# Products that nobody reads on TensorE in the prologue and the first three tiles, and ScalarE's table with its first work

## The chip, the cores and the metric

One core of one Trainium2 chip. The metric is the time of one execution in microseconds on the device; of several runs the median counts.

## What is computed

A block of a network on 2048 tokens of 512 features: a layer of fast weights (16 heads of 32 features, chunks of 16 tokens, a state matrix that every chunk reads and rewrites), and a feed-forward layer whose weights are rounded to eight bits. Cut to what matters:

```python
x = L0_attn_x                                   # (1, 2048, 512), float32
x = x + _layernorm(attn(_layernorm(x)))
x = x + _layernorm(ffn(_layernorm(x)))

# attn: q = silu(x @ Wq); k = x @ Wk, normalised by head; v = x @ Wv; beta = 2 sigmoid(x @ Wbeta)
def step(S, inp):                               # one chunk of 16 tokens, all heads
    qi, ki, vi, ei = inp
    kh = einsum('bchd,bhde->bche', ki, S)       # read the state
    kh_hat = (kh - mean(kh)) * rsqrt(var(kh) + EPS)
    gw = (w * kh_hat + b - (vi - ki)) * w
    v_new = (gw - mean(gw) - kh_hat * mean(gw * kh_hat)) * rstd
    A = tril(qi @ ki.T) * eta
    qh = qi @ S - A @ v_new
    o = qi + _ln(qh, w, b)
    S = S - (ki * eta).T @ v_new                # write the state
    return S, o
# then o * sigmoid(x @ Wg1 @ Wg2), a norm by head, @ Wo
# ffn: (silu(x @ gate) * (x @ up)) @ down, 512 -> 1536 -> 512, weights rounded to float8
```

## The kernel before

The kernel is written engine by engine: `build` holds one block for each of SyncE (DMA issues), TensorE, ScalarE, GpSimd and VectorE, and each runs its own list of instructions in order. Semaphores join them; the classes `Steps` and `Each` count the steps of a stage, so that `pe.wait_ge(*prep_v.at("kR", t))` waits until VectorE has made kR of tile t.

Tokens come in 16 tiles of 128 (`t`), a tile in 8 chunks of 16 (`j`). In each engine `timeline(body, prologue)` runs the prologue once and then `body` tile by tile, and in it chunk by chunk. One chunk is a cycle through four engines: TensorE reads the state (`read_state`, lines 535 and 544: kh and the first part of qh), GpSimd takes the power for the norm (`rho`, line 1137), VectorE makes VX (line 1458), TensorE multiplies it up (`write_state`, lines 558 and 566), VectorE adds it to the state (line 1465). Between them stand pieces of other stages at fixed chunks: the projections of the next tile (q at chunk 1, k at chunk 2, v at chunk 4), the gates and the centring product `prep_cen` at chunks 5 and 6 (line 453), Wo of the tile before at chunk 7 (line 583), and, from the fourth tile on, the feed-forward layer of earlier pairs of tiles (lines 607 and 640). In TensorE's body the pieces of a chunk are queued between `read_state` and `write_state`, or behind `write_state`.

In the first four to five tiles the other engines also round the feed-forward weights, one piece of 128 x 512 a chunk (VectorE, ScalarE twice, GpSimd, VectorE: lines 1566, 961, 963, 1225, 1576). `early(n)` is true for tiles 1 to 3: their preparation uses banks of PSUM that the feed-forward layer doesn't need yet, Y and U4 among them. Y[1] takes the transposed keys of the next tile in chunk 5 (`prep_kT`), which VectorE then turns into kR.

Before the tiles comes the prologue. It prepares tile 0 in a chain: x is loaded, VectorE takes its statistics (line 1337), GpSimd the power, ScalarE scales it (line 944), TensorE transposes it (line 433), ScalarE copies it out as xnT (line 803), and TensorE multiplies it by Wk, Wg1, Wbeta, Wv and Wq as these land (line 426). ScalarE squares k (line 1110), VectorE sums it (line 1751), GpSimd takes the root (2.91 us), VectorE makes kn (line 1755), and so on until chunk 0 can begin, near 29 us.

All products have float32 operands. A projection is done in halves: two products, each with 64 columns of weights into its own half of the partitions of a bank. The table of ScalarE's functions is loaded automatically ahead of the first function that the loaded one does not hold.

Of the kernel before, what the change touches and what calls it, by code (L numbers as in the profile page):

```python
# [11 lines left out]
ACT = mybir.ActivationFunctionType  # L12
# [72 lines left out]
def build(nc, x, wq, wk, wv, wo, wbeta, wg1, wg2, norm_w, ln_w, ln_b, gate_w, up_w, down_w,  # L85
# [15 lines left out]
    with ctx:  # L101
# [3 lines left out]
        def sem(name):  # L105
            return ctx.enter_context(nc.semaphore(name))
# [13 lines left out]
        cst = sb("cst", NCONST)  # L120
# [9 lines left out]
        rR, kR = sb("rR", D), sb("kR", D)  # L130
# [52 lines left out]
        s_mask = sem("s_mask")  # L183
        s_zero, s_eps, s_pad = sem("s_zero"), sem("s_eps"), sem("s_pad")
        s_setup, s_wos, s_half, s_late = (sem(n) for n in ("s_setup", "s_wos", "s_half", "s_late"))
        s_early = sem("s_early")
        s_x = sem("s_x")
        s_xr, s_out = ([sem(f"{n}{k}") for k in range(4)] for n in ("s_xr", "s_out"))

# [157 lines left out]
        def early(n):  # L347

            return 1 <= n <= 3
# [62 lines left out]
        def _(pe):  # L412
# [10 lines left out]
            def proj(dst, W, n, blocks=range(KD)):  # L423
                for k in blocks:
                    for lo in HALVES:
                        ins = mm(dst[lo, :], half(xnT, k, lo), W[:, k * n:(k + 1) * n],  # L426
                                 start=(k == 0), stop=(k == KD - 1), skip_group_check=True)
                return ins

            def turn(dst, src, one):  # L430

# [242 lines left out]
            def body(t, s, h):  # L674
                norm, prep, scan, post, tail = live(t)
                if t >= NT:
                    drain(t)
                    return
                o = 1 - s
                ffn = rounds(t, s, h)  # L680
                for j in range(NC):
                    if scan:
                        read_state(t, j, s)

                    if j == 0:
                        for p, r in half_done(t, s, h):
                            ffn_down(p, r, 0)
                            ffn_down(p, r, 1)
                        if prep:
                            prep_xnT(t + 1)  # L690
                        if early(t):
                            prep_gate(t)
                        if t > 0 and early(t + 1):
                            prep_q(t + 1, (0, 1))
                        if 0 in ffn:
                            ffn_g(*ffn[0])
                            ffn_u(*ffn[0], 0)
                    if j == 1:
                        if t == 0:
                            prep_q(1, (0, 1, 2))  # L700
                        elif early(t + 1):
                            prep_q(t + 1, (2, 3))
                        elif prep:
                            prep_q(t + 1)
                        for p, r in left_over(t, s, h):
                            ffn_down(p, r, 0)
                    if j == 2:
                        if s and is_pair(h - 1):
                            pair_xT(h - 1)
                        if prep:  # L710
                            prep_k(t + 1)
                    if j == 3 and 1 in ffn:
                        ffn_g(*ffn[1])
                        ffn_u(*ffn[1], 0)
                    if j == 4 and prep:
                        prep_vv(t + 1, False)
                    if j == 5:
                        if 0 in ffn:
                            ffn_down(*ffn[0], 0)
                            ffn_down(*ffn[0], 1)  # L720
                        if prep:
                            prep_kT(t + 1)
                        if early(t + 1):
                            prep_dT(t + 1)
                            prep_beta(t + 1)
                        if 2 in ffn:
                            ffn_g(*ffn[2])
                    if j == 6:
                        if prep and not early(t + 1):
                            prep_dT(t + 1)  # L730
                        if 2 in ffn:
                            ffn_u(*ffn[2], 0)
                            ffn_u(*ffn[2], 1)
                        if early(t + 1):
                            prep_cen(t + 1)
                        elif prep:
                            prep_gate(t + 1)
                    if j == 7 and post:
                        post_wo(t - 1)
                    if scan:  # L740
                        write_state(t, j, s)

                    if j == 0 and 0 in ffn:
                        ffn_u(*ffn[0], 1)
                    if j == 1:
                        if t == 0:
                            prep_q(1, (3,))
                        for p, r in left_over(t, s, h):
                            ffn_down(p, r, 1)
                    if j == 2 and prep:  # L750
                        prep_qT(t + 1)
                    if j == 3 and 1 in ffn:
                        ffn_u(*ffn[1], 1)
                    if j == 4 and prep:
                        prep_vv(t + 1, True)
                    if j == 5 and prep and not early(t + 1):
                        prep_beta(t + 1)
                    if j == 6 and prep and not early(t + 1):
                        prep_cen(t + 1)
                    if j == 7 and prep:  # L760
                        prep_brow(t + 1)

            def prologue():

                pe.wait_ge(s_const, 16)
                pe.wait_ge(norm_a.sem, norm_a.at("xn", 0))
                turn(PA[0], xn, prep_t.one("xnT"))
                pe.wait_ge(*prep_a.at("xnT", 0))
                pe.wait_ge(s_wk, 16)
                proj(PA[1][:, :], Wk, D).then_inc(*prep_t.one("k"))  # L770
                pe.wait_ge(s_early, 16 * 2)
                gate_in(Y[0])
                proj(Y[0][:, P:P + H], Wb, H).then_inc(*prep_t.one("beta"))
                pe.wait_ge(s_wv, 16)
                proj(Y[1][:, :], Wv, D).then_inc(*prep_t.one("v"))
                pe.wait_ge(s_wq, 16)
                proj(G[:, :], Wq, D, (0, 1))
                pe.wait_ge(*prep_v.at("kn", 0))
                turn(PA[0], kn, prep_t.one("kT2"))
                turn(PA[1], kn, prep_t.one("kT1"))  # L780
                pe.wait_ge(*prep_v.at("d", 0))
                turn(U4, dv, prep_t.one("dT"))
                proj(G[:, :], Wq, D, (2, 3)).then_inc(*prep_t.one("q"))
                pe.wait_ge(*prep_v.at("bx", 0))
                fixed(Y[0][:, 0:P], C_REP, bx[:, :], prep_t.one("brow"))
                pe.wait_ge(*prep_a.at("rT", 0))
                fixed(Y[1][:, :], C_CEN, rT[:, :], prep_t.one("cen"))
                pe.wait_ge(*prep_a.at("q", 0))
                turn(G, qtok, prep_t.one("qT"))
                pe.wait_ge(s_small, 16 * 6)  # L790
                pe.wait_ge(s_pad, 4)
                gate_out(U4)
                pe.wait_ge(s_half, 1)
                pe.wait_ge(s_mask, 2)
# [4 lines left out]
        def _(act):  # L799
# [304 lines left out]
                            diag_k(t + 1, 0)  # L1104

            def prologue():
                x_norm(0)
                prep_xnT(0)
                act.wait_ge(*prep_t.at("k", 0))
                fn(o1[:, :], PA[1][:, :], ACT.Square).then_inc(*prep_a.one("ksq"))  # L1110
                act.wait_ge(*prep_t.at("beta", 0))
                take_g1(Y[0])
                fn(bt[:, :], Y[0][:, P:P + H], ACT.Tanh, scale=0.5).then_inc(*prep_a.one("beta"))
                act.wait_ge(s_zero, 1)
                prep_BDk(0, 0, 0)
                act.wait_ge(*prep_t.at("q", 0))
                fn(qtok[:, :], G[:, :], ACT.Silu).then_inc(*prep_a.one("q"))
                prep_qT(0, 0, G)
                chunk_q(0, 0, 0)
                act.wait_ge(s_zero, 2)  # L1120
                diag_q(0, 0, 0)
                act.wait_ge(s_const, 16)
                diag_k(0, 0)
                act.wait_ge(*prep_t.at("gate", 0))
                fn(thT[:, :], U4[:, :], ACT.Tanh, scale=0.5).then_inc(*prep_a.one("th"))
                x_norm(1)
                act.wait_ge(s_zero, 3)
# [203 lines left out]
        def _(dve):  # L1331
# [402 lines left out]
                        exponent(u)  # L1734

            def prologue():
                nc.vector.memset(S, 0.0).then_inc(s_mask, 1)
                nc.vector.memset(pads[:, :, 0:1], PAD)
                nc.vector.memset(pads[:, :, 1:2], -PAD).then_inc(s_mask, 1)
# [107 lines left out]
```

## Time and profile before

| | us |
|---|---|
| median of 3 runs | 895.18 |
| lowest, highest | 894.36, 895.8 |
| profiled execution, its own time | 895.25 |
| its span, first to last instruction | 893.4 |
| TensorE busy in the span | 789.3 (88%) |
| VectorE busy | 676.8 (76%) |
| ScalarE busy | 499.1 (56%) |
| GpSimd busy | 480.1 (54%) |

The chain of work that ended last is 61% TensorE, 15% VectorE, 9% GpSimd, 8% ScalarE. The mean granted clock of TensorE is 0.948 of full speed. A share of 1.00 is 2.4 GHz, 0.50 is 1.2 GHz. The views say for each instruction or group when it started, how long it took and how long its engine sat idle before it, with what ended that wait. Where the page gives a line such as L426, it is a line of the kernel before; some lines are those of a helper that many stages share, so the tiles' names tell the stage.

### The profile page before, as it was taken

The numbers are of one execution on the slowest core, as the hardware profiler recorded it, in microseconds if no ns is written. First come the engines' busy times: TensorE is split into PE (matmuls) and PEld (weight loads), VectorE is DVE, ScalarE is ACT, GpSimd is POOL, SyncE is SP. The second block draws the span as 40 slices with busy tenths as digits, with TensorE's granted clock in tenths as the row PEclk, the third lists the DMA queues.
The fourth block names the chain that finished last, engine by engine and source line by source line (L and its number), as shares of the span: only waits on it lengthen the run. The fifth ranks groups of instructions, "written<-read, shape, count | busy, mean of one in ns | idle before, by whom it ended". The sixth has DMA issues, their size and how long they took to land.

```text
span 893.4 us, 22874 instructions
## 1 busy us (share of the span) xinstructions
PE 789.3 (88%) x8272; PEld 555.8 (62%) x8272; DVE 676.8 (76%) x2703; ACT 499.1 (56%) x1328; POOL 480.1 (54%) x848
## 2 busy tenths in 40 slices
PE   6767677787978999999999999999999999978896
PEld 2444433446656676766677676766676767666795
DVE  2777887878878787878887888778777878767544
ACT  1767575666757555564647465556555564633331
POOL 4455746566555555656464656465564656445300
PEclk9887887888989999999999999999999999979998
DMA  8011120120111001000100000000100010001000
GB/s 270 25 42 56 36 73 23 39 69 26 61 36 29 23 2 48 2 25 2 49 2 26 1 27 25 25 1 3 48 3 25 2 49 2 2 1 37 12 24 25
DMA packets 16721, 28.48 MB, mean 32 GB/s; under 512 B 3520, under 2 KB 3520, under 8 KB 16608
## 3 DMA queue, kind: packets, MB, share of 16 engines
q1 hardware_dynamic: 16608, 27.02, 9.7%
q8 instruction: 66, 1.08, 0.5%
q14 instruction: 47, 0.39, 0.1%
HBM read 22.82 MB, written 4.19 MB: 30 GB/s over the span
## 4 chain that ended last, share of the span: by engine, by line
PE 61%; DVE 15%; POOL 9%; ACT 8%; issue 5%; DMA 1%; POOLq 0%; SPq 0%; DVEq 0%; ACTq 0%
PE bank L607 18%; PE bank L426 16%; PE bank L640 7%; PE bank L558 4%; PE bank L583 4%; POOL rho L1137 3%; PE bank L433 3%; PE bank L535 3%; ACT BDk L856 2%; PE bank L544 2%; PE bank L566 2%; DVE f L1531 1%; DVE work L1449 1%; PE bank L447 1%; PE bank L453 1%
## 5 line engine op out<-in xcount | busy, mean ns | idle before, releaser
L1137 POOL TENSOR_TENSOR rho<-sy,cst 128x2 f32<-128x2 f32 x128 | 89.5, 699 | 239.7 <-DVE sy L1422 239.7
L1465 DVE TENSOR_TENSOR SQ<-SQ,bank 128x128 f32<-128x128 f32 x128 | 36.8, 287 | 86.1 <-PE bank L558 85.2
L558 PEld LDWEIGHTS bank<-VX,BDkR 128*64 128x64 f32 x1024 | 46.1, 141 | 87.9 <-issue 38.1
L558 PE MATMUL bank<-VX,BDkR 128*64 128x64 f32 x1024 | 57.3, 234 | 38.4 <-DVE VX L1458 38.4
L911 ACT ACTIVATE qhR<-bank 128x64 f32<-128x64 f32 x128 | 28.3, 221 | 105.2 <-PE bank L566 104.9
L870 ACT ACTIVATE BDkR<-kR,cst 128x128 f32<-128x128 f32 x256 | 81.4, 397 | 0.0
L640 PE MATMUL bank<-DW,fh 128*128 128x512 f32 x188 | 80.4, 428 | 0.6 <-DVE fl L1538 0.6
L856 ACT ACTIVATE BDk<-bank 32x256 f32<-32x256 f32 x124 | 46.5, 375 | 53.8 <-DVE kR L1364 46.1
L640 PE MATMUL bank<-DW,fl 128*128 128x512 f32 x188 | 75.2, 400 | 0.0
L1444 DVE SCALAR_TENSOR_TENSOR work<-work,rho,rR 128x32 f32<-128x32 f32 x256 | 53.1, 249 | 26.4 <-POOL rho L1137 25.8
L535 PEld LDWEIGHTS bank<-SQ,BDk 128*64 128x64 f32 x1024 | 46.5, 142 | 37.9 <-issue 34.1
L607 PE MATMUL bank<-xh,UW 128*128 128x256 f32 x384 | 67.1, 298 | 1.2 <-DVE f L1531 1.2
L544 PE MATMUL bank<-SQ,BDq 128*64 128x32 f32 x1024 | 54.6, 227 | 14.2 <-ACT qhR L911 13.0
L607 PE MATMUL bank<-xh,GW 128*128 128x256 f32 x384 | 65.9, 294 | 1.4 <-DVE xl L1520 1.3
L426 PE MATMUL bank<-Wv,xnT 128*64 128x512 f32 x256 | 65.7, 634 | 0.0
L535 PE MATMUL bank<-SQ,BDk 128*64 128x48 f32 x1024 | 56.9, 232 | 8.1 <-DVE SQ L1465 6.3
L426 PE MATMUL bank<-Wk,xnT 128*64 128x512 f32 x256 | 62.8, 635 | 0.7 <-ACT xnT L803 0.7
L426 PE MATMUL bank<-Wq,xnT 128*64 128x512 f32 x256 | 62.5, 627 | 0.0
L607 PE MATMUL bank<-xl,UW 128*128 128x256 f32 x384 | 62.4, 286 | 0.0
L607 PE MATMUL bank<-xl,GW 128*128 128x256 f32 x384 | 62.3, 285 | 0.0
L583 PE MATMUL bank<-Wo,o 128*64 128x512 f32 x256 | 59.6, 607 | 1.7 <-DVE o L1502 1.7
L607 PEld LDWEIGHTS bank<-xh,GW 128*128 128x128 f32 x384 | 54.1, 194 | 4.2 <-DVE xl L1520 1.8
(165 smaller groups left out, 2130.1 us busy)
## 6 DMA issues: line engine op xcount, KB each, us to landing
xt<-in_x SPq DMA_DIRECT2D x16, 256.0 KB, 2.9
x<-in_x SPq DMA_DIRECT2D x16, 256.0 KB, 2.8
out<-x SPq DMA_DIRECT2D x16, 256.0 KB, 2.0
yb<-in_gate_w SPq DMA_DIRECT2D x12, 256.0 KB, 2.8
yb<-in_up_w SPq DMA_DIRECT2D x12, 256.0 KB, 2.7
yb<-in_down_w SPq DMA_DIRECT2D x12, 256.0 KB, 2.6
Wk<-in_wk SPq DMA_DIRECT2D x1, 1024.0 KB, 6.7
Wv<-in_wv SPq DMA_DIRECT2D x1, 1024.0 KB, 8.3
```

The source lines that it names most:

```text
L426: ins = mm(dst[lo, :], half(xnT, k, lo), W[:, k * n:(k + 1) * n], start=(k == 0), stop=(k == KD - 1), skip_group_check=True)
L535: ins = mm(KAv[gp * 64:(gp + 1) * 64, gh, 0:48], bdk(s)[:, gh * NC + j, gp, :], SQv[:, 2 * gh + gp, :], start=True, stop=True, skip_group_ ...
L544: ins = mm(QH[gp * 64:(gp + 1) * 64, gh * DH:(gh + 1) * DH], bdq[:, j // 4, 2 * gp + gh, j % 4, :], S[:, 2 * gh + gp, :], start=(gh == 0), ...
L558: ins = mm(dS[p, e], bdkr[:, gh, j % 4, p], VX[:, e], start=True, stop=True, skip_group_check=True)
L583: ins = mm(PA[1][lo, :], half(ogT, g, lo), Wo[:, g * D:(g + 1) * D], start=(g == 0), stop=(g == 3), skip_group_check=True)
L607: ins = mm(b[:, q * PAIR:(q + 1) * PAIR], W[:, k * I + m * P:k * I + (m + 1) * P], part[:, k * PAIR:(k + 1) * PAIR], start=(part is xh and ...
L640: ins = mm(Y[k][:, :], part[:, q * PAIR + k * P:q * PAIR + (k + 1) * P], DW[:, m * D:(m + 1) * D], start=(m == 0 and n == 0), stop=(m == M ...
L856: ins = fn(bdk(s)[q, :, gp, own(h)], PA[1][p:p + 32, 256 * a:256 * a + 256].rearrange("p (m c) -> p m c", c=CH), ACT.Copy)
L870: ins = fn(bdkr[:, :, place, h * DH:(h + 1) * DH], kR[:, :].rearrange("p (gh j e) -> p gh j e", gh=2, e=DH)[:, :, js], ACT.Identity, scale ...
L1137: tt(dst, src, cst[:, C_NH:C_NH + n], ALU.pow).then_inc(*one)
L1444: stt(out=g2(g)[:, gh], in0=g2(u)[:, gh], scalar=rho[:, gh:gh + 1], in1=r_j[:, gh, :], op0=ALU.mult, op1=ALU.add).then_inc(*scan_v.one(f"g ...
L1465: tt(S, S, dS.rearrange("p (g e) -> p g e", e=DH), ALU.add).then_inc(*scan_v.one("S"))
```

## The change

`idle(n, src)` issues 2n products of 64 weight columns by 256 moving columns into Y[1], with start and stop both set, and nothing reads them. In the prologue seven pairs (14 products) run on `work`, which VectorE has cleared first, and two pairs between the transposes of x and Wk. In the tiles there are groups of four pairs (8 products) on the constants `cst`: at chunk 3 of tiles 0, 1 and 2, between `read_state` and `write_state`; at chunk 6 of the same tiles, ahead of `prep_cen`; at chunk 7 of tile 0. The groups at chunk 3 and 6 wait until what stood in Y[1] has been read. ScalarE starts with a Silu of one column of `work` into `rk`, ahead of everything else, and before that waits for the cleared `work`.

```diff
-        s_early = sem("s_early")
+        s_early, s_blank = sem("s_early"), sem("s_blank")
@@ TensorE
+            def idle(n, src):
+
+                for _ in range(n):
+                    for lo in HALVES:
+                        mm(Y[1][lo, 0:256], src[:, lo], src[:, 0:256], start=True, stop=True,
+                           skip_group_check=True)
+
@@ body(t, s, h)
+                    if j == 3 and early(t + 1):
+                        pe.wait_ge(*(prep_v.at("kR", t) if t else prep_v.at("rR", 0)))
+                        idle(4, cst)
                     if j == 4 and prep:
                         prep_vv(t + 1, False)
...
                         if early(t + 1):
+                            pe.wait_ge(*prep_v.at("kR", t + 1))
+                            idle(4, cst)
                             prep_cen(t + 1)
                         elif prep:
                             prep_gate(t + 1)
                     if j == 7 and post:
                         post_wo(t - 1)
+                    if j == 7 and t == 0:
+                        idle(4, cst)
                     if scan:
                         write_state(t, j, s)
@@ prologue
+                pe.wait_ge(s_blank, 1)
+                idle(7, work)
                 pe.wait_ge(s_const, 16)
                 pe.wait_ge(norm_a.sem, norm_a.at("xn", 0))
                 turn(PA[0], xn, prep_t.one("xnT"))
+                idle(2, work)
                 pe.wait_ge(*prep_a.at("xnT", 0))
@@ ScalarE, prologue
+                act.wait_ge(s_blank, 1)
+                fn(rk[:, 0:1], work[:, 0:1], ACT.Silu)
                 x_norm(0)
@@ VectorE, prologue
+                nc.vector.memset(work[:, :], 0.0).then_inc(s_blank, 1)
                 nc.vector.memset(S, 0.0).then_inc(s_mask, 1)
```

## Rows read from the trace of the kernel before

**Rows 1.** Stretches: length, PE, PEld, DVE, ACT, POOL busy us, clock, DMA share, GB/s.

```profile
65.90:79.50 13.60, 8.27 (x86) 6.41 (x88) 9.70 (x46) 10.12 (x25) 7.07 (x14) 0.50 0.17 44
...
281.00:786.00 505.00, 489.08 (x5403) 346.47 (x5401) 404.78 (x1701) 295.53 (x831) 292.04 (x537) 1.00 0.06 17
```

**Rows 2.** Chain of work of the prologue: start us, us, what.

```profile
7.05 1.10 PE bank L433 x4
...
8.83 6.54 PE bank L426 x16
...
16.02 0.70 DVE kss L1751
...
24.77 1.28 ACT L1117
...
26.07 0.61 ACT q_kn_th L1117
```

**Rows 3.** Timeline of the prologue: start us, us, engine, line, operation, [idle before it].

```profile
0.83 0.17 DVE L1737 MEMSET SQ<- 128x128 f32 x1 [0.83 <-PEq L1837]
...
3.75 0.70 DVE L1337 BATCH_NORM_STATS2 st_p<-xt 128x6 f32<-128x512 f32 x1 [0.89 <-DMA xt<-in_x]
...
6.10 0.81 ACT L944 ACTIVATE xn_dv_rT<-xt,nb_p,rs_p 128x512 f32<-128x512 f32 x1 [4.08 <-POOL nb_p L1146]
...
8.99 0.43 SPq L360 DMA_DIRECT2D Wq<-in_wq  x1
...
13.15 0.24 PEld L426 LDWEIGHTS bank<-Wk,xnT 128*64 128x64 f32 x2 [0.62 <-issue]
...
13.37 0.16 DVE L1749 TENSOR_SCALAR nwK<-nw 128x4 f32<-128x4 f32 x1
...
16.07 3.63 PE L426 MATMUL bank<-Wv,xnT 128*64 128x512 f32 x16
...
25.47 1.03 PE L453 MATMUL bank<-xn_dv_rT,cst 128*64 128x512 f32 x4
...
26.72 0.66 PE L433 MATMUL bank<-cst,q_kn_th 128*128 128x128 f32 x4 [0.22 <-ACT q_kn_th L1117]
```

**Rows 4.** DMA issues: what, KB each, median us from issue to landing.

```profile
Wq<-in_wq SPq DMA_DIRECT2D x1, 1024.0 KB, 7.0
```

**Rows 5.** Chain of work in the first tiles, as in rows 2.

```profile
42.87 3.49 PE bank L426 x16
...
53.35 3.77 PE bank L426 x12
...
72.83 0.67 POOL rho L1137
...
101.22 3.73 PE bank L426 x12
...
115.60 1.98 PE bank L453 x4
...
119.55 3.96 PE bank L583 x16
...
151.25 4.31 PE bank L426 x12
...
170.17 4.25 PE bank L583 x16
...
183.65 6.03 PE bank L426 x16
```

**Rows 6.** Timeline of TensorE in tiles 0 and 1, as in rows 3.

```profile
51.34 0.45 PE L558 MATMUL bank<-VX,BDkR 128*64 128x64 f32 x8 [3.40 <-DVE VX L1458]
...
68.10 1.98 PE L453 MATMUL bank<-xn_dv_rT,cst 128*64 128x512 f32 x4 [3.29 <-ACT xn_dv_rT L879]
...
75.08 0.69 PE L558 MATMUL bank<-VX,BDkR 128*64 128x64 f32 x8 [3.03 <-DVE VX L1458]
...
98.98 0.69 PE L558 MATMUL bank<-VX,BDkR 128*64 128x64 f32 x8 [4.85 <-DVE VX L1458]
```

## Prediction

> **What bounds the kernel now.** I read four views, in this order. First the stretches of granted clock: from 281 to 786 us TensorE is busy 489 of 505 us at the full level (share 1.00, 2.4 GHz), so there nothing but TensorE matters and the change adds nothing there. In the first tiles it is another kernel: between 31 and 172 us the share falls to 0.50 (1.2 GHz) in eight stretches, of which the longest, 13.6 us, is shown; four more follow up to 281 us [rows 1]. Second, the chain of waits of the prologue: the first projection, Wk, is 6.54 us of it, and ScalarE's second table load stands in it with 1.28 us [rows 2]. Third, the timeline there: while Wk runs, two weight loads come every 0.24 + 0.62 = 0.86 us, and the equally large projection Wv after it takes 3.63 us. So Wk ran at the low level, although the record of the clock, which has no entry that early, shows 1.00 [rows 3]. Fourth, the chain in the tiles: Wv's first twelve products take 3.77, 3.73 and 4.31 us in tiles 0 to 2, where the Wk of tile 0, sixteen products at the full level, takes 3.49 us; the centring product takes 1.98 us, against 1.03 in the prologue [rows 3, 5]. What TensorE did before each fall: it had little to do, because write_state waited for VX of VectorE (3.40, 4.85, 3.03 us) or prep_cen for rT of ScalarE (3.29 us) [rows 6].
>
> **The price of the products.** A pair of 512 columns costs 0.86 us at the low level and 3.63 / 8 = 0.45 at the full one [rows 3]. A pair of 256 columns, as idle issues, I take at half: 0.43 and 0.23. So idle(4) is 1.7 or 0.9 us, idle(7) at most 3.0, idle(2) 0.86 or 0.45. Not less than the array's share, and not more than the 512-column price, since weights have the same 64 columns; that bounds idle(4) by 3.4 us.
>
> **Prologue, set-up.** VectorE's clearing of work is 256 columns; SQ's 128 cost 0.17 us, so I say 0.3. It begins where SQ's does now, at 0.83. It lies in VectorE's 0.89 us wait for x: nothing. ScalarE's table load and a Silu of one column (under 0.3 us) lie in its 4.08 us wait for nb_p: nothing [rows 3]. idle(7) starts when work is cleared, near 1.2 us, and is through by 4.2, before the transposes at 7.05 [rows 2]: nothing, and with 2.8 us to spare even if it starts late.
>
> **Prologue, Wk.** idle(2) fills the 0.69 us in which TensorE waited for xnT between the transposes and Wk; at the low level it needs 0.86 and costs 0.17. The gain is bounded from both sides. High end: all sixteen products at the full level, 6.54 - 3.49 = 3.0 us; but the next step, kss on VectorE, cannot begin before VectorE's setup products end at 13.37 + 0.16, against 16.02 now, so at most 2.5 us counts [rows 2, 3, 5]. Low end: the seven early products are forgotten by the time of the transposes, and the rise comes only as much sooner as unbroken work starts sooner (7.05 instead of 8.83, 1.8 us), which halves the price of 1.8 us of work: 0.9 us. I take **1.9 us**, nearer the high end because the added work in front is 3.0 us against 1.8. Behind it: Wq was issued at 8.99 and landed 7.0 us later, at 16.0; it is needed when Wv's products end, 16.07 + 3.63 - 1.9 = 17.8, so the load stays hidden, with 1.8 us to spare [rows 3, 4].
>
> **Prologue, table.** Silu of q stands behind the load (24.77 to 26.05). Without it, it would begin when Wq's products end, near 25.47, a gain of 0.6 us for ScalarE. But the transposes that read its result are queued behind the centring product, 25.47 + 1.03 = 26.50, and began at 26.72 [rows 2, 3]. I take **0.2 us**, bounds 0.2 and 1.28. By the Trainium skill (ScalarE: Activation LUTs, What ACT_TABLE_LOAD costs) a switch of sets costs about 1.38 us of draining beside a load of 1283 ns; that would make the sum up to 1.4 us larger. The trace agrees on the load, but has Silu at 26.07, 0.02 us behind it [rows 2], so the measurement decides and the term stays.
>
> **Chunk 3 of tiles 0 to 2.** idle(4) stands between read_state and write_state; behind it waits only write_state, which waits for VX anyway (3.40 and 4.85 us in tiles 0 and 1, near 3.2 in tile 2), so 0.9 to 1.7 us of products hide [rows 6]. Its own wait (rR, or kR of this tile) is over before the tile begins. What could be won if the clock stays high: twelve products at the full level are 12/16 x 3.49 = 2.62 us, so 1.15, 1.11 and 1.69 us, and about 0.4 us each for the small products of state before them (0.69 in place of 0.45 for one such group): 5.2 us together [rows 5, 6]. But idle(4) leaves 2.4 to 4.0 us of each wait empty, and the clock of before fell around just such empty waits. I take a quarter: **1.3 us** (bounds -0.5 and 5.2).
>
> **Chunk 6.** idle(4) waits for kR of the next tile, which VectorE makes ahead of the state that read_state has already waited for, so the wait holds nothing up. Behind it stands prep_cen, which waits 3.29 us for rT, and this covers 1.7 us [rows 6]. Here TensorE has also just come from the gate products, so the emptiness starts later. In tiles 1 and 2 cen, the state products and Wo are on the chain: cen 1.98 - 1.03 = 0.95; state some 0.4; Wo 3.96 - 3.49 = 0.47 and 4.25 - 3.49 = 0.76; together 1.8 and 2.1 us [rows 3, 5]. I take six tenths: **2.3 us** (bounds 0 and 3.9). In tile 0 it is worth nothing by itself, as the chain runs through GpSimd there (rho at 72.83 waits for GpSimd's queue, not for TensorE's products) [rows 5].
>
> **Chunk 7 of tile 0.** The third group sits in the 3.03 us wait for VX [rows 6]. At stake: write_state, brow, the transposes and the reading of tile 1's first state at 0.50. I take **0.6 us** (bounds 0 and 1.2).
>
> **The sum.** 1.9 + 0.2 + 1.3 + 2.3 + 0.6 = 6.3 us, from the profiled execution's 895.25 us (a span of 893.4 and 1.85 around it; the median 895.18 is the same within 0.1): **889.0 us**. Everything behind the third tile moves ahead by this and the low stretches there fall elsewhere; 16 products took 6.03 us on the chain at 183.65 [rows 5], 2.5 us more than at the full level, so one such block more or less, plus or minus 2.5, is the uncertainty of the rest. For this kernel 0.2% (1.8 us) is about what a measurement can tell from no change.
>
> **Rivals.**
> A. *The groups are too short.* 2.4 to 4.0 us of each wait stay empty, the clock falls as before, and only the prologue's terms are left: 895.25 - 2.1 = 893.1. For it: each of these waits [rows 6] lies at a low stretch. Against it: in chunk 6 the products follow close on the gate products of chunk 5, so TensorE's work there becomes one longer run. By the Trainium skill (TensorE: Matmul & The Clock Gate, Part 1) the moment of the change isn't tied to the kernel's start and differs between runs; then placed products would hit in some runs and miss in others, and give this result in part. The three times of before lie within 1.44 us, which speaks for little variation.
> B. *All groups hold the clock up.* All high ends: 2.5 + 0.2 + 5.2 + 3.9 + 1.2 = 13.0, so 882.2. Against it the 4.85 us wait of tile 1.
> C. *The lost clock comes back elsewhere, slower.* With everything 2 us earlier the falls meet large blocks that ran at the full level, as the Wk of tile 0 (3.49 us) [rows 5]. One block costs 2.5 us and uses up the prologue's 2.1; from two on, without gains in the tiles, it is slower: 893.1 + 5.0 = 898.1. Against it: such blocks keep TensorE busy, and in the rows the clock was low after waits.
> D. *The prologue does not react* (products of zeros, or the second table load remains because the first set lacks a function): 0 to 0.9 us there, and the tiles as in A: 894.3 to 895.4.
>
> **How the numbers follow.** Forecast (886.5 to 891.5) 0.50; A 0.22; B 0.11; C 0.06; D 0.11. The range takes in the forecast and A, and of B the part down to 884.5, where half of the high ends come true: 884.5 to 893.8. Faster than 893.4: forecast, B and most of A, 0.81; within 0.2%: the rest of A and D, 0.13; slower: 0.06.
>
> **What the profile after would show.** Wk's sixteen products in 3.5 to 5.6 us in place of 6.54; one table load, and the transposes of q right behind the centring product; kss about 2 us earlier than 16.02. In the tiles cen near 1.0 us in tiles 1 and 2, and Wv's twelve products under 3.2 us where the chunk 3 group worked. VX to write_state must not wait for products: an idle product that ends after VX would be the sign of a wrong cover. Wrong would be the prediction where Wk still takes 6.5 us, where the low stretches of chunk 3 and 6 stand as before (A), or where new ones stand under Wk and Wq of tiles 1 to 4 (C).

## The result, and the profile after

| | before | after |
|---|---|---|
| median of 6 runs, us | 895.05 | 890.64 |
| lowest, highest | 893.9, 895.8 | 889.25, 892.16 |
| profiled execution, its own time | 895.25 | 891.66 |
| its span | 893.4 | 889.9 |
| mean granted clock | 0.948 | 0.963 |

After stands to before as **0.9959 [0.9946, 0.9972]**: the change gains 4.4 us of the medians, and 3.6 us between the two profiled executions. The forecast was 889.0, with a range that holds 890.64.

The head of the page after, with the busy times, the granted clock in 40 slices (tenths) and the shares of the chain that ended last:

```profile
span 889.9 us, 23171 instructions
...
PE 800.5 (90%) x8420; PEld 562.4 (63%) x8420; DVE 674.8 (76%) x2704; ACT 496.6 (56%) x1328; POOL 480.2 (54%) x848
...
PEclk9898997988989999999999999999999999979999
...
PE 59%; DVE 15%; POOL 10%; ACT 8%; issue 5%; SPq 1%; DMA 1%; POOLq 0%; DVEq 0%; ACTq 0%
```

TensorE is 11 us busier and the span 3.5 us shorter. The stretches of after answer to [rows 1]; the columns are the same:

```profile
65.90:79.50 13.60, 10.39 (x120) 6.78 (x118) 9.94 (x48) 10.77 (x27) 7.51 (x16) 0.87 0.20 57
...
31.00:175.00 144.00, 112.01 (x1288) 65.56 (x1288) 115.47 (x473) 95.41 (x245) 81.63 (x129) 0.91 0.16 45
```

The same stretch of 144 us in a second profile of the kernel before:

```profile
31.00:175.00 144.00, 101.43 (x1148) 60.78 (x1148) 115.01 (x467) 96.55 (x246) 82.08 (x131) 0.81 0.16 45
```

The 13.6 us that ran at 0.50 before now have a mean of 0.87, and the 144 us of the first three tiles 0.91 in place of 0.81. As a share of 0.50 costs half, the time at the low level went from 0.19 x 2 x 144 = 55 us to 0.09 x 2 x 144 = 26 us. That is half of it, and yet only some 4 us came of it. Where they went is read from the prologue and from the tiles.

The timeline of the prologue after answers to [rows 2, 3]:

```profile
0.73 1.28 ACT L1126 ACT_TABLE_LOAD   x1 [0.73 <-PEq L1858]
...
1.19 5.04 PE L434 MATMUL bank<-work 128*64 128x256 f32 x28 [1.19 <-DVE work L1757]
...
6.80 0.63 PE L440 MATMUL bank<-cst,xn_dv_rT 128*128 128x128 f32 x4 [0.57 <-ACT xn_dv_rT L961]
7.35 1.08 PE L434 MATMUL bank<-work 128*64 128x256 f32 x8
...
10.25 3.65 PE L426 MATMUL bank<-Wk,xnT 128*64 128x512 f32 x16 [1.82 <-DMA Wk<-in_wk]
...
13.94 0.60 ACT L1130 ACTIVATE o<-bank 128x512 f32<-128x512 f32 x1 [5.89 <-PE bank L426]
...
15.20 0.16 DVE L1766 TENSOR_TENSOR wbF<-wF,bF 128x4 f32<-128x4 f32 x1 [10.79 <-DMA bF<-in_ln_bf]
...
15.59 0.68 DVE L1772 TENSOR_REDUCE kss<-o 128x16 f32<-128x512 f32 x1
...
18.07 1.92 PE L426 MATMUL bank<-Wq,xnT 128*64 128x512 f32 x8
...
25.02 0.60 ACT L1137 ACTIVATE q_kn_th<-bank 128x512 f32<-128x512 f32 x1 [0.71 <-PE bank L426]
...
25.99 0.66 PE L440 MATMUL bank<-cst,q_kn_th 128*128 128x128 f32 x4
```

The load of bF in its chain of waits, and the load of Wk among the DMA issues (KB, us from issue to landing):

```profile
10.31 4.86 DMA bF<-in_ln_bf
```

```profile
Wk<-in_wk SPq DMA_DIRECT2D x1, 1024.0 KB, 8.5
```

Wk runs wholly at the full level, 3.65 us in place of 6.54. But it starts at 10.25 in place of 8.83, as its load lands late, and kss (15.59 in place of 16.02) no longer waits for it: ScalarE's square ends at 13.94 + 0.60 = 14.54, but VectorE stands in its set-up until the last small vector, bF, has landed at 15.17. The second table load is gone. Wq follows Wv at 18.07 without a wait, so that its load stays hidden [rows 4].

TensorE's timeline in tiles 0 to 2 after answers to [rows 5, 6]:

```profile
35.84 4.35 PE L426 MATMUL bank<-Wq,xnT 128*64 128x512 f32 x12
...
47.65 1.93 PE L434 MATMUL bank<-cst 128*64 128x256 f32 x16
...
51.21 0.45 PE L565 MATMUL bank<-VX,BDkR 128*64 128x64 f32 x8 [1.63 <-DVE VX L1478]
...
52.67 4.46 PE L426 MATMUL bank<-Wv,xnT 128*64 128x512 f32 x12
...
70.59 3.19 PE L434 MATMUL bank<-cst 128*64 128x256 f32 x16
...
74.93 0.45 PE L565 MATMUL bank<-VX,BDkR 128*64 128x64 f32 x8 [1.16 <-DVE VX L1478]
...
87.49 4.97 PE L426 MATMUL bank<-Wk,xnT 128*64 128x512 f32 x16
...
98.36 0.45 PE L565 MATMUL bank<-VX,BDkR 128*64 128x64 f32 x8 [2.53 <-DVE VX L1478]
...
99.83 2.79 PE L426 MATMUL bank<-Wv,xnT 128*64 128x512 f32 x12
...
110.71 1.96 PE L434 MATMUL bank<-cst 128*64 128x256 f32 x16
...
114.19 1.08 PE L460 MATMUL bank<-xn_dv_rT,cst 128*64 128x512 f32 x4 [1.53 <-ACT xn_dv_rT L896]
...
116.54 3.66 PE L590 MATMUL bank<-Wo,o 128*64 128x512 f32 x16
...
135.89 6.36 PE L426 MATMUL bank<-Wk,xnT 128*64 128x512 f32 x16
...
148.84 4.18 PE L426 MATMUL bank<-Wv,xnT 128*64 128x512 f32 x12
...
166.82 3.66 PE L590 MATMUL bank<-Wo,o 128*64 128x512 f32 x16
```

Every group ends before what it stands in front of is ready: 1.16 to 2.53 us of each wait remain. The centring product and Wo run at the full level in this execution, and so does Wv in tile 1 (2.79 in place of 3.95 us in the same view of before). Wv in tile 0 is slower than before (4.46 in place of 4.00) and in tile 2 a little quicker (4.18 in place of 4.53): there the clock falls elsewhere. Wk of the next tile has become slower, 4.97 in place of 3.63 us in tile 1 and 6.36 in place of 5.27 in tile 2, which the prediction had named as the sign of rival C. It costs nothing here: the power behind it is as far ahead of before as the one in front, within 0.01 us (GpSimd starts them at 89.28 and 96.06 us in tile 1, in before at 89.92 and 96.69). And where the products are quick, the next-late path ends the stretch. The chain of after in chunk 6 of tile 1, where cen and Wo stood before [rows 5]:

```profile
112.63 1.50 ACT xn_dv_rT L896 x4
114.14 0.62 ACT x L978
...
114.78 0.73 ACT x L980
...
115.64 1.27 POOL yb L1245
...
117.49 0.61 DVE GW L1596
```

It now runs through the rounding of the feed-forward weights on ScalarE, GpSimd and VectorE, and not through TensorE.

To set two traces against each other I take the power of each chunk (`rho` on GpSimd), which every chunk's step passes through. How much later it starts than in the first profile of before, in us, by tile and chunk, from the timelines of GpSimd (negative is earlier; the last column is the end of the span):

| | 0.0 | 0.3 | 1.0 | 1.6 | 2.0 | 2.6 | 3.0 | 4.0 | end |
|---|---|---|---|---|---|---|---|---|---|
| before, absolute | 30.18 | 49.05 | 78.87 | 113.60 | 126.43 | 165.00 | 178.15 | 232.42 | 893.4 |
| after | -0.73 | -0.13 | -0.62 | -1.42 | -1.99 | -2.55 | -3.37 | -3.08 | -3.5 |
| prologue alone | -1.26 | -2.06 | -1.83 | -2.35 | -2.60 | -2.70 | -2.80 | -2.85 | -3.4 |
| groups in the tiles alone | 0.87 | 0.82 | 0.36 | 0.43 | 0.11 | -1.16 | -1.97 | -2.52 | -3.0 |
| after, kss first | -1.54 | -0.65 | -1.13 | -0.66 | -1.22 | -1.38 | -2.20 | -2.84 | -3.5 |
| after, kss first, a group in chunk 0 | -2.21 | -4.19 | -4.70 | -5.46 | -6.04 | -6.59 | -7.41 | -7.05 | -7.5 |

Each row is one execution, and executions of one kernel lie up to 4 us apart (893.05 to 897.07 in 21 runs of before). The row of the prologue alone is that kernel's quickest execution of ten: it ended 3.4 us early, while the median of the ten gains 0.6. So the rows tell where an execution gained, and the medians what the kernel is worth. The clock goes with these differences: of 62 executions of before, the 27 with a mean granted clock of 0.948 or less average 895.66 us, the 18 with 0.951 or more 893.37.

### The profile page after: what moved, and what is told of

Same layout as the page of the kernel before. It is cut to its first block, busy times and chain, and to the rows that moved or that the text cites. A ratio compares the mean times of both kernels' runs of the same rounds, so it can differ in the third digit from the quotient of the medians.

```text
span 889.9 us, 23171 instructions
## 1 busy us (share of the span) xinstructions
PE 800.5 (90%) x8420; PEld 562.4 (63%) x8420; DVE 674.8 (76%) x2704; ACT 496.6 (56%) x1328; POOL 480.2 (54%) x848
## 3 DMA queue, kind: packets, MB, share of 16 engines
HBM read 22.82 MB, written 4.19 MB: 30 GB/s over the span
## 4 chain that ended last, share of the span: by engine, by line
PE 59%; DVE 15%; POOL 10%; ACT 8%; issue 5%; SPq 1%; DMA 1%; POOLq 0%; DVEq 0%; ACTq 0%
PE bank L614 18%; PE bank L426 16%; PE bank L647 7%; PE bank L565 4%; POOL rho L1157 3%; PE bank L440 3%; PE bank L590 3%; PE bank L542 2%; ACT BDk L873 2%; PE bank L551 2%; PE bank L573 2%; DVE work L1469 2%; DVE f L1551 1%; PE bank L454 1%; DVE work L1473 1%
```

## The experiments

Two theories stood against each other. **T**: the gain is made in the tiles by the raised clock, and the prologue's part is lost to the loads. **A**, the rival of the prediction: the groups in the tiles are too short, and only the prologue pays. The times of before given below are of the same chip and hour as the kernel's.

**1. The table alone.** The kernel before with the clearing of `work` and the Silu, and no products.

```diff
+                act.wait_ge(s_blank, 1)
+                fn(rk[:, 0:1], work[:, 0:1], ACT.Silu)
...
+                nc.vector.memset(work[:, :], 0.0).then_inc(s_blank, 1)
```

> Only ScalarE's early Silu (and the clearing of work that it waits for); no added products. Theory (prediction): one table load instead of two, Silu of q starts 0.6 us earlier but its transposes stand behind the centring product, so the first rho comes 0.2 to 0.3 us before the 30.18 us of before and the time is about 894.8 us. Loads as before: Wk lands near 8.3 us. Rival (it is the table or the Silu that delays the loads in the changed kernel): Wk lands near 10 us here too.

Measured: 895.07 us, before 894.73, ratio 1.0001 [0.9991, 1.0010]. In its profile the first power is 0.50 us early, of which 0.22 is already there at kss (15.80), which leaves 0.28 for the table. It is too little to be seen in the median. The timeline of its prologue shows something else:

```profile
9.81 5.32 PE L426 MATMUL bank<-Wk,xnT 128*64 128x512 f32 x16 [1.81 <-DMA Wk<-in_wk]
```

The load is late here too, with no added product in the program: it takes no added product to delay it.

**2. The prologue alone.** The kernel before with the cleared `work` and the 14 and 4 products of the prologue.

```diff
+                pe.wait_ge(s_blank, 1)
+                idle(7, work)
...
+                idle(2, work)
```

> Only the added products of the prologue (seven and two pairs), no Silu, none in the tiles. In the changed kernel Wk ran at the full clock but started at 10.25 us, when its load landed. Theory 1 (TensorE's reading of SBUF slows the loads that run at the same time): Wk lands near 10 us, the small loads near 15 us, and the first rho comes 0.4 to 0.5 us earlier than 30.18 us; time about 894.5 us. Theory 2 (the loads differ from one execution to the next): Wk lands near 8.3 us, VectorE's set-up ends near 13.5 us, the first rho comes about 2.4 us earlier, 27.8 us; time about 892.7 us.

Measured: 894.17 us, ratio 0.9992 [0.9978, 1.0006]: half a microsecond, not to be told from nothing. Its timeline:

```profile
9.80 3.65 PE L426 MATMUL bank<-Wk,xnT 128*64 128x512 f32 x16 [1.48 <-DMA Wk<-in_wk]
...
14.76 0.68 DVE L1763 TENSOR_REDUCE kss<-o 128x16 f32<-128x512 f32 x1
```

Wk is at the full level. Against the first profile of before, whose load was early, kss is 1.26 us earlier, and 1.58 against the second (16.34, kernel 5 below), whose load was as late as here. So the late load and the set-up (which ends just ahead of kss) take only a part of what the level gives, and theory T is too simple in this. As the medians differ by 0.6 us alone, most executions seem to lose the rest behind the prologue; the single profile, of the quickest one, can't show it.

**3. The tiles alone.** The kernel before with the three groups.

```diff
+                    if j == 3 and early(t + 1):
+                        pe.wait_ge(*(prep_v.at("kR", t) if t else prep_v.at("rR", 0)))
+                        idle(4, cst)
...
+                            pe.wait_ge(*prep_v.at("kR", t + 1))
+                            idle(4, cst)
                             prep_cen(t + 1)
...
+                    if j == 7 and t == 0:
+                        idle(4, cst)
```

> Only the groups of products in tiles 0 to 2; prologue and table as before. Theory A (the groups hold the clock up wherever they stand, their gain is their own): tile 3 starts 2.5 to 3.0 us earlier than before, time about 892.3 us. Theory B (what they gain depends on where the clock's changes fall, and they fall elsewhere without the prologue's part): the gain by tile differs by 1 us and more from the changed kernel's (0.5 at the end of tile 0, 1.4 each in tiles 1 and 2).

Measured: 891.33 us, ratio 0.9953 [0.9934, 0.9972], the whole change's gain. Its stretch of 144 us and its Wk:

```profile
31.00:175.00 144.00, 109.89 (x1286) 65.87 (x1288) 116.72 (x476) 97.03 (x248) 82.62 (x131) 0.91 0.15 45
```

```profile
9.80 6.41 PE L426 MATMUL bank<-Wk,xnT 128*64 128x512 f32 x16 [1.76 <-DMA Wk<-in_wk]
```

Rival A is refuted: it is the groups in the tiles that pay, and the clock there is as high as in the whole change. The prologue runs as before, at the low level.

**4. The set-up behind kss.** The whole change, and VectorE sums k before it waits for the small vectors. This tells whether the set-up is what holds kss.

```diff
+                dve.wait_ge(*prep_a.at("ksq", 0))
+                red(kss[:, :], heads(o1), AX_X, ALU.add).then_inc(*prep_v.one("kss"))
                 dve.wait_ge(s_small, 16 * 6)
                 tt(wbF[:, :], wF[:, :], bF[:, :], ALU.mult).then_inc(s_setup, 1)
...
-                dve.wait_ge(*prep_a.at("ksq", 0))
-                red(kss[:, :], heads(o1), AX_X, ALU.add).then_inc(*prep_v.one("kss"))
```

> The changed kernel with VectorE's five set-up operations (which wait for the small loads) moved behind the sum of squares kss. Theory 1 (in the changed kernel the late small loads, not Wk, set the time of the prologue's chain): kss starts 1.0 us earlier, right after ScalarE's squares, and the first rho too; time 889.6 us where this gain stays. Rival (chunk 1 of tile 0 gives it back, as the clock's fall there stands still while the work moves): first rho 1.0 us earlier, tile 1 not; time within 0.3 us of the changed kernel.

Measured: 888.68 us, ratio 0.9933 [0.9914, 0.9952]. Timeline and chain of its prologue:

```profile
14.67 0.69 DVE L1766 TENSOR_REDUCE kss<-o 128x16 f32<-128x512 f32 x1 [10.35 <-ACT o L1130]
```

```profile
1.63 8.58 DMA Wk<-in_wk
...
10.35 3.67 PE bank L426 x16
```

kss is 0.92 us earlier and waits for ScalarE's square; the first power is 0.81 us earlier than in after. The set-up was the holder; behind it now the load of Wk bounds, 8.58 us of chain. In this profile (891.72, the longest of its four times) 0.52 of the 0.81 is left at chunk 3 of tile 0, at chunk 6 of tile 1 the kernel is 0.76 us behind after, and the spans are equal at the end; the median is 1.7 to 2.0 us below the two medians of after, but the interval overlaps with theirs.

**5. The kernel before once more**, unchanged, in a second profile: is the first profile's prologue typical?

> The kernel before, unchanged, profiled once more. In its first profile Wk landed at 8.35 us and VectorE's set-up began at 13.05; in five kernels with parts of the change Wk landed at 9.6 to 10.3 us, also where TensorE has no added products ahead of it. Theory 2 (the loads differ between executions, whatever the kernel): Wk lands here at 9.5 us or later, and kss starts at 16.5 us or later. Theory 3 (what all five have in common, the clearing of work on VectorE, delays the loads): Wk lands near 8.3 us again.

Measured: 895.3 us. Its timeline:

```profile
9.55 6.12 PE L426 MATMUL bank<-Wk,xnT 128*64 128x512 f32 x16 [1.67 <-DMA Wk<-in_wk]
...
16.34 0.69 DVE L1751 TENSOR_REDUCE kss<-o 128x16 f32<-128x512 f32 x1 [1.56 <-ACT o L1110]
```

It isn't. The load of Wk took 6.7 us in the first profile of before and 7.8 to 8.6 in all thirteen others, whatever the kernel. The prediction was made from the one profile in which Wk was in time.

**6 and 7. Chunk 3 alone, and chunks 6 and 7 alone**, without the prologue's part: which groups pay, and do they add up? Both are kernel 3 with the other groups taken out:

```diff
                     if j == 3 and early(t + 1):
                         pe.wait_ge(*(prep_v.at("kR", t) if t else prep_v.at("rR", 0)))
                         idle(4, cst)
...
-                            pe.wait_ge(*prep_v.at("kR", t + 1))
-                            idle(4, cst)
...
-                    if j == 7 and t == 0:
-                        idle(4, cst)
```

and for kernel 7

```diff
-                    if j == 3 and early(t + 1):
-                        pe.wait_ge(*(prep_v.at("kR", t) if t else prep_v.at("rR", 0)))
-                        idle(4, cst)
```

> Only the groups at chunk 3 of tiles 0 to 2. From the changed kernel's trace they bring 0.8 and 0.7 us in tiles 1 and 2 and nothing in tile 0: time about 893.2 us. Theory A (each group works alone): that gain. Theory B (a group works only where TensorE enters the wait at the full clock and little of it stays empty, which the other groups help): less than 0.5 us in all.

> Only the groups at chunk 6 of tiles 0 to 2 and at chunk 7 of tile 0. From the changed kernel's trace: 0.5 us at the end of tile 0, 0.6 and 0.8 in tiles 1 and 2, so about 1.9 us, time about 892.8 us. If the two kinds of groups add up, this and the one with chunk 3 alone together give the 4.2 us of the kernel with all groups; if not, one of them needs the other.

Measured, against 894.84 of before: chunk 3 alone 891.13 us, ratio 0.9962 [0.9945, 0.9979]; chunks 6 and 7 alone 892.12, ratio 0.9969 [0.9952, 0.9986]. Each pays, and chunk 3 alone far more than expected (893.2 had been). By the middle values they gain 3.4 and 2.8 us, 6.2 together, against 4.2 for all groups: that they don't add up is likely by this, but the intervals are too wide to show it. In its profile kernel 7 is only 0.45 us ahead of before at the start of tile 3, where after is 3.37, and 2.2 ahead at tile 4: part of the gain of one place is had later by itself, without the other groups.

**8. Half of each group.** Kernel 3 with two pairs in place of four.

```diff
-                        idle(4, cst)
+                        idle(2, cst)
```

> All groups of the tiles, but half as long: two pairs in place of four, no prologue's part and no Silu. One group then takes about 0.95 us at the full clock, which is the price that the prediction had put on a whole group; the trace shows 1.93 for that. Theory (the prediction's sum was made for groups of half the length): with half groups 2.4 to 4.0 us of each wait stay empty and less than half of the whole groups' 4.2 us is won, time 893 us or more. Rival (a short group is enough, as it breaks the wait in two): 4 us as with the whole groups, about 891 us.

Measured: 891.45 us, ratio 0.9967 [0.9949, 0.9985], beside 0.9953 [0.9934, 0.9972] of whole groups. A difference is not to be told; the mean clock in the 144 us is 0.87, between 0.81 and 0.91. The length of a group, then, isn't the sharp condition that rival A made of it.

**9. The change once more**, unchanged, with the next three, on one chip.

> The changed kernel, unchanged, beside the two below on one chip. If the groups' effect holds from chip to chip, its ratio to before is 0.995 to 0.997 (0.9959 so far), about 891 us. In the profile: Wk at the full clock from its first product, started by its load between 9.5 and 10.5 us; kss held by VectorE's set-up, the first rho near 29.4 us.

Measured: 890.41 us, before 894.82, ratio 0.9951 [0.9937, 0.9964], as in the first comparison. But the clock falls at other places in this execution of the same kernel. Its TensorE in tiles 1 and 2:

```profile
99.44 4.48 PE L426 MATMUL bank<-Wv,xnT 128*64 128x512 f32 x12
...
117.27 4.98 PE L590 MATMUL bank<-Wo,o 128*64 128x512 f32 x16
...
149.27 2.79 PE L426 MATMUL bank<-Wv,xnT 128*64 128x512 f32 x12
```

Wv of tile 1 and Wo behind the group of chunk 6 are slow here, which ran at the full level in the first profile (2.79 and 3.66), and Wv of tile 2 is quick, which was slow there (4.18). So one profile doesn't tell which products a group speeds up in the next execution.

**10. Wv's load behind the small ones.** The whole change, with SP issuing 1 MB of Wv after the six small loads.

```diff
-            matrix(Wv, wv, s_wv)
             for dst, src in ((Wg2, wg2), (nw, norm_w), (wR, ln_w), (bR, ln_b), (wF, ln_wf), (bF, ln_bf)):
                 sp.dma_start(dst[0:DG, :] if dst is Wg2 else dst[:, :], src).then_inc(s_small, 16)
+            matrix(Wv, wv, s_wv)
```

> The changed kernel with the load of Wv issued after the six small loads instead of before them. Theory 2 (in the changed kernel the prologue is bound by its loads, which share the queues with Wv): Wk lands at 8.5 us or earlier, the small loads by 11 us, so kss starts near 13 us instead of 15.6 and the first rho near 27 us, 2 us and more ahead of the changed kernel; Wv, needed near 13 us, lands by then or costs a part. Rival (the loads in front, x and the constants, hold Wk up, not those behind): Wk still lands near 10 us and kss starts near 14.6. In time: 889 us where tile 0 to 3 keep the gain; the changed kernel's time where the moments at which the clock changes decide and not the start.

Measured: 889.42 us, ratio 0.9942 [0.9926, 0.9957]. Its timeline:

```profile
10.08 3.65 PE L426 MATMUL bank<-Wk,xnT 128*64 128x512 f32 x16 [1.65 <-DMA Wk<-in_wk]
...
11.43 0.16 DVE L1766 TENSOR_TENSOR wbF<-wF,bF 128x4 f32<-128x4 f32 x1 [7.04 <-DMA bF<-in_ln_bf]
...
14.40 0.69 DVE L1772 TENSOR_REDUCE kss<-o 128x16 f32<-128x512 f32 x1 [2.49 <-ACT o L1130]
```

The small vectors are there 3.8 us earlier, and kss waits for ScalarE again: Wv in front of them was what held them. Wk is as late as before (8.3 us), so Wv behind it isn't what delays Wk. What does was not found.

**11. The best of the findings.** Kernel 4, and in chunk 0 of tile 0 a group ahead of the transposes, where TensorE waits for ScalarE and the clock is low through the first part of Wq (4.35 us in after).

```diff
                     if j == 0:
...
+                        if t == 0:
+                            pe.wait_ge(*prep_v.at("rR", 0))
+                            idle(4, cst)
                         if prep:
                             prep_xnT(t + 1)
```

> The kernel with kss ahead of VectorE's set-up (888.7 us, ratio 0.9933), and one more group of four pairs at chunk 0 of tile 0, ahead of the transposes of tile 1's x, where TensorE waits 2.2 us and the clock has been low behind it in every profile (4.35 us for Wq's first part in the changed kernel, 2.8 at the full clock). Theory: the group holds the clock up there, Wq's first part takes 2.8 us, tile 0's chunk 2 starts 1.5 to 2.0 us earlier; time 887 us. Rival (the wait of 1 us before and the rest of this one are still empty and the clock falls all the same, or what is won is lost at the next change of the clock): within 0.7 us of 888.7.

Measured: 886.94 us (884.73 to 887.99), ratio **0.9909 [0.9893, 0.9926]**, the best here; its interval lies below that of after on the same chip, 0.9951 [0.9937, 0.9964]. TensorE's timeline in chunks 0 and 1:

```profile
28.92 1.93 PE L434 MATMUL bank<-cst 128*64 128x256 f32 x16
31.29 0.65 PE L440 MATMUL bank<-cst,xn_dv_rT 128*128 128x128 f32 x4 [0.45 <-ACT xn_dv_rT L964]
...
33.26 2.80 PE L426 MATMUL bank<-Wq,xnT 128*64 128x512 f32 x12
```

The group hides in the wait, the transposes take 0.65 in place of 1.12 us, Wq's first part 2.80 in place of 4.35, and the 4.19 us that are won by chunk 3 of tile 0 are still there at the end (7.5).

**12. Kernels 10 and 11 together.**

> The best of the versions: the added group at chunk 0 of tile 0 and kss ahead of the set-up (ratio 0.9909 to before), and Wv's load behind the six small ones (alone on the changed kernel 0.9942 against 0.9951 in the same call). Theory (in the prologue either of the two removes the same wait of kss, so they don't add up): first rho near 28 us as in both, ratio 0.990 to 0.992, about 887 us. Rival (the earlier small loads free something of their own, as the last kernel of one profile ended at 885.8 us of span): ratio below 0.989.

Measured: 887.28 us, before 895.20, ratio 0.9928 [0.9907, 0.9949]: no better than kernel 11. So nothing is seen of an earlier landing of the small vectors once kss no longer waits for them. The interval is wide and reaches that of after, though kernel 12 holds both parts of kernel 11: the size of kernel 11's gain rests on its own five times.

## Why the prediction was right, and where it was not

Direction and range were right, and the likeliest case with them: more than the prologue's share was gained, and less than all high ends. The sum came out at 6.3 us against 3.6 in the profiles and 4.4 in the medians. That the forecast still held it is in part luck. The tiles' three terms add to 4.2 us, and kernel 3 gains 4.2 (2.5 to 5.9 by its interval), but the parts came out otherwise: chunk 3 alone gains 3.4 against 1.3, chunks 6 and 7 alone 2.8 against 2.9. The prologue's two terms add to 2.1, and neither kernel 1 nor kernel 2 can be told from before. Term by term, measured between the two profiles by the starts of the powers:

| term | predicted, us | measured, us |
|---|---|---|
| table | 0.2 | 0.3 |
| Wk | 1.9 | 0.4 |
| chunk 1 of tile 0, seen by chunk 3 | not listed | -0.6 |
| chunk 3, tiles 0 to 2 | 1.3 | 1.5 |
| chunk 6, tiles 0 to 2 | 2.3 | 1.4 |
| chunk 7 of tile 0 | 0.6 | 0.5 |
| rest | 0 (plus or minus 2.5) | 0.1 |

**Wk is the step that failed**, and by more than any other. Its mechanism was right: the products lift the clock, and all sixteen records run at the full level, which was the high end. But the step took two dates of one profile for fixed: that Wk can start at 8.83, and that VectorE's set-up is through at 13.53 ("so at most 2.5 us counts"). In after Wk starts at 10.25 and the set-up ends at 15.68. The 0.4 is the size against an execution with an early load. Over seven profiles of kernels with none of the added products ahead of Wk, kss starts at 15.80 to 17.04 (mean 16.51); in the three with them and VectorE in its old order (runs 2, 9 and after) at 14.76 to 15.59 (mean 15.21): 1.3 us against the 1.9 predicted. And little of that reaches the end: kernel 2 gains 0.6 us (-0.5 to 2.0 by its interval). So the step failed twice, in the dates and in taking what is won ahead of the tiles as won for good. Kernels 1 and 5 show that the loads are late without the added products; kernel 4 shows that the set-up held kss (0.92 us), kernel 10 that Wv's load held the set-up.

**The price of the products** was mis-sized by two. A group of four pairs takes 1.93 us at the full level and 3.19 where the clock changed in it, against 0.9 and 1.7; the fourteen in the prologue take 5.04 us against "at most 3.0", and are through at 6.23, not 4.2. I took each two records of a float32 product for two products. It cost nothing, since the waits were longer still: 0.6 us are left ahead of the transposes at 6.80, in place of the 2.8 that I had counted on. The bound of 3.4 us held it.

**Chunk 3** came out near the prediction in these profiles, and otherwise in its parts: 0 in tile 0, 0.8 and 0.7 in tiles 1 and 2, and in run 9 0, 0 and 1.4. **Chunk 6** was mis-sized, though each product ran as said in this execution (cen 1.08, Wo 3.66): I had left out what is next late. In tile 1 the chain goes through the rounding on ScalarE, GpSimd and VectorE, and of 1.8 us at stake 0.6 was won; in tile 2 0.8 of 2.1. In tile 0 nothing, as predicted. **Chunk 7** and the **table** were right. The trace of after has the table load at 0.73 and Silu of q at 25.02, 0.97 us before the transposes: the cover by the centring product was read rightly.

**Chunk 1 of tile 0** was missing in the sum: Wq's first part stands on the chain there with the clock low under most of it, 4.35 us against 3.74 in the same place before, and 0.6 us of the prologue's gain is given back by chunk 3. This is in small what rival C described, and kernel 11 shows what it is worth to mend it.

**Rival A** was wrong, and by the opposite of its own statement: kernel 3, without the prologue, has the whole gain, and kernel 2, with the prologue alone, has none that can be measured. **D** fell as well: products of zeros do lift the clock, since the transposes of x, which have only such products ahead of them, take 0.63 us in after in place of 1.10 [rows 2], and Wk runs at the full level from its first product in kernel 2 as in after. By the Trainium skill (TensorE: Matmul & The Clock Gate, Part 1) the moment at which the clock rises isn't tied to the kernel's start and differs between runs. The trace agrees: in three kernels with none of the added products ahead of Wk (5, 1 and 3), it started at 9.55, 9.81 and 9.80 and took 6.12, 5.32 and 6.41 us, all at first at the low level.

Why half of the low-level time is worth only 4 us is answered in part. Argued from the timelines: most of these stretches had their low clock while TensorE was not what ended last, so that a product in half the time only waits longer, as in the chain through the rounding above. Not settled is the levelling of the starts: kernel 3 begins tile 0 1.6 us later than after and kernel 4 0.8 us earlier, and by tile 4 they are 0.6 and 0.2 us from it. It fits a clock that falls at other moments in each execution and takes back or gives what came before. That it falls at other moments is shown by the two profiles of the changed kernel (Wo of tile 1 in 3.66 and in 4.98 us), and the times of before go with its mean (895.66 and 893.37 us above); that this is what levels the starts is a reading and not a finding, as no run here held the clock still.

## What to carry to other kernels

Where products of an engine run at its low clock behind a wait for another engine, products that nobody reads inside that wait can pay, and the places are found one by one: the price of the product must be taken from a row with the same operand type and width, the group must end within the wait, as each did here, and the gain ends where the next-late engine takes over. Ahead of a chain's start look first at what the loads allow, in more than one profile, since a load that was in time in one of fourteen profiles and late in thirteen is most of why a term of 1.9 us came out at 0.4 between the first two profiles. The larger gain was in the places that the change had left out, chunk 0 of tile 0 and the order of VectorE's prologue: 0.9909 in place of 0.9951 on one chip, and 0.9928 for kernel 12, which has the same two and an earlier landing of the small vectors, on another.

## What was not expected of the hardware

The same load of 1 MB, first in its queue after x and the constants, landed 6.7 us after its issue in one profile and 7.8 to 8.6 in thirteen, and a small vector of 2 KB, queued behind it and behind Wv, held VectorE to 15.2 us in after and to 11.43 when Wv was issued after it. Products of a cleared tile lift the clock: with them ahead (5.04 and 1.08 us), the transposes of x took 0.63 us in place of 1.10, and Wk ran at the full level from its first product, although TensorE had just waited 1.82 us for it. And the mean granted clock of the first three tiles went from 0.81 to 0.91 with the groups and to 0.87 with half of each, while the times of the two in the kernels without the prologue's part (891.33 and 891.45 us) can't be told apart. In two executions of one kernel the same products ran at different levels: Wo of tile 1 took 3.66 and 4.98 us, Wv of tile 2 4.18 and 2.79.
